# Two adds per chunk of a graph layer's base, moved from VectorE to GpSimd

## What was changed

The two adds of each chunk are issued by GpSimd in the function `finish_base`, which waits for the copy of the self product. In GpSimd's stream it stands behind the start of the load of chunk i+2, and ahead of that of chunk i+3. VectorE's two functions go, and its first output waits for the finished base instead.

```diff
         @block.gpsimd
         def _(pool):
+            def finish_base(i):
+
+                pool.wait_ge(self_saved, i + 1)
+                if i == 0:
+                    pool.wait_ge(consts_loaded, 16)
+                nc.gpsimd.tensor_tensor(base[:, chunk_cols(i)], base[:, chunk_cols(i)], x_raw[:, chunk_cols(i)], ALU.add
+                                        ).then_inc(base_has_x, 1)
+                pool.wait_ge(base_has_x, i + 1)
+                rows = by_slab(base[:, chunk_cols(i)])
+                nc.gpsimd.tensor_tensor(rows, rows, bias_rows(0), ALU.add).then_inc(base_ready, 1)
...
                 pool.wait_ge(slab_used, max(PAIR * (i - 2) - 7, 4))
                 pool.dma_start(x_raw[:, chunk_cols(i)], x_rows[i]).then_inc(rows_loaded[i], 16)
+                finish_base(i - 2)
+            finish_base(CHUNKS - 2)
+            finish_base(CHUNKS - 1)
             for i in range(CHUNKS):
                 pool.wait_ge(applied_saved, i + 1)
...
-            def base_plus_x(i):
-                dve.wait_ge(self_saved, i + 1)
-                nc.vector.tensor_tensor(base[:, chunk_cols(i)], base[:, chunk_cols(i)], x_raw[:, chunk_cols(i)], ALU.add
-                                        ).then_inc(base_has_x, 1)
-
-            def add_base_bias(i):
-                dve.wait_ge(base_has_x, i + 1)
-                if i == 0:
-                    dve.wait_ge(consts_loaded, 16)
-                rows = by_slab(base[:, chunk_cols(i)])
-                nc.vector.tensor_tensor(rows, rows, bias_rows(0), ALU.add).then_inc(base_ready, 1)
-
             def first_output(c):
 
                 dve.wait_ge(applied, c + 1)
+                dve.wait_ge(base_ready, c + 1)
...
-                        if u == 13 and b in (3, 5):
-                            base_plus_x((b - 3) // 2)
-                        if u == 13 and b in (4, 6):
-                            add_base_bias((b - 4) // 2)
...
-                        if slab == 22:
-                            base_plus_x(2)
-                        if slab == 23:
-                            add_base_bias(2)
...
-                        if slab == 14:
-                            base_plus_x(c)
-                        if slab == 15:
-                            add_base_bias(c)
```

## What the kernel has to compute

```python
h = jnp.maximum(_layernorm(x), 0.0)
x = x + (h @ W_self.T + (adj @ h) @ W_neigh.T + b)     # first layer
h = jnp.maximum(_layernorm(x), 0.0)
g = jax.nn.relu(jnp.matmul(adj, jnp.matmul(h, W1)) + b1)
g = jax.nn.relu(jnp.matmul(adj, jnp.matmul(g, W2)) + b2)
out = x + g
```

## Baseline

| | before |
|---|---|
| time, median of 3 runs | 2180.39 us (2179.93 to 2180.75) |
| profiled execution: its own time, its span | 2180.3 us, 2178.5 us |
| TensorE busy | 2164.9 us (99%) |
| VectorE busy | 1662.8 us (76%) |
| ScalarE busy | 1418.8 us (65%) |
| GpSimd busy | 18.4 us (1%) |
| granted TensorE clock | 1.00 |
| stage 80 to 120 us: PE, VectorE, ScalarE busy of 40 us | 40.00, 37.09, 35.25 us |
| same stage: DMA engines' busy share, GB/s | 0.96, 364 |

### One profiled run, no edit

One profiled execution on the slowest core, in us unless ns is written; L12 is line 12 of the kernel. 1 busy time (PEld: TensorE's weight loads), 2 busy tenths in 40 slices (PEclk: granted clock), 3 DMA queues, 4 the chain that ended last, 5 costly groups with the idle time before them and its releaser, 6 DMA issues.

```text
span 2178.5 us, 27282 instructions
## 1 busy us (share of the span) xinstructions
PE 2164.9 (99%) x9820; PEld 1798.1 (83%) x9820; DVE 1662.8 (76%) x1744; ACT 1418.8 (65%) x1552; POOL 18.4 (1%) x40
## 2 busy tenths in 40 slices
PE   8999999999999999999999999999999999999999
PEld 7888888888888888888888888888888888888887
DVE  8998878786776765866878686777786777777799
ACT  8898776675665654655766565666675666656575
POOL 0000000000000000000000000000000000000000
PEclk9999999999999999999999999999999999999999
DMA  9998888686766665766877676767676767778795
GB/s 363 367 360 331 310 309 291 249 305 253 263 253 222 242 231 193 262 239 215 311 275 293 236 293 233 271 266 270 255 294 253 271 249 291 267 271 308 291 362 204
DMA packets 85122, 600.32 MB, mean 276 GB/s; under 512 B 9456, under 2 KB 9712, under 8 KB 14000
## 3 DMA queue, kind: packets, MB, share of 16 engines
q1 hardware_dynamic: 80352, 579.90, 71.8%
q0 software_dynamic: 4688, 19.34, 2.4%
HBM read 590.81 MB, written 8.39 MB: 275 GB/s over the span
## 4 chain that ended last, share of the span: by engine, by line
PE 95%; DVE 2%; ACT 1%; DMA 1%; issue 1%; SPq 0%; DVEq 0%; ACTq 0%
PE lead_acc L873 52%; PE side_acc L873 27%; PE work_ps L873 14%; PE work_ps L815 2%; DVE a_rest L634 1%; DMA a_ring<-in_adj_t 1%; ACT a_high L473 1%; PE side_acc L815 1%; DVE g_rest L638 0%; PE work_ps L808 0%; ACT h_all L430 0%; DVE stats L577 0%; PE lead_acc L889 0%; DVE mean_var L586 0%; DVE x_buf L627 0%
## 5 line engine op out<-in xcount | busy, mean ns | idle before, releaser
L634 DVE TENSOR_TENSOR a_rest<-a_ring,a_high 128x1024 fp32r<-128x1024 f32 x1104 | 1326.0, 1221 | 493.4 <-ACT a_high L473 481.7
L473 ACT ACTIVATE a_high<-a_ring 128x1024 fp32r<-128x1024 f32 x1104 | 1161.4, 1058 | 718.0 <-PE side_acc L873 596.8
L873 PE MATMUL lead_acc<-a_high,g_high 128*128 128x512 f32 x1738 | 540.3, 392 | 3.0 <-DVE g_rest L638 2.5
L873 PE MATMUL lead_acc<-a_rest,g_high 128*128 128x512 f32 x1738 | 535.8, 389 | 0.0
L873 PE MATMUL lead_acc<-a_high,g_rest 128*128 128x512 f32 x1738 | 535.2, 389 | 0.0
L873 PEld LDWEIGHTS lead_acc<-a_rest,g_high 128*128 128x128 f32 x1738 | 326.3, 188 | 68.3
L873 PEld LDWEIGHTS lead_acc<-a_high,g_rest 128*128 128x128 f32 x1738 | 326.3, 188 | 68.0
L873 PEld LDWEIGHTS lead_acc<-a_high,g_high 128*128 128x128 f32 x1738 | 322.4, 188 | 71.6 <-DVE a_rest L634 3.3
L873 PE MATMUL side_acc<-a_high,g_high 128*128 128x512 f32 x896 | 276.4, 390 | 1.4 <-DVE g_rest L638 1.4
L873 PE MATMUL side_acc<-a_high,g_rest 128*128 128x512 f32 x896 | 276.0, 389 | 0.0
L873 PE MATMUL side_acc<-a_rest,g_high 128*128 128x512 f32 x896 | 275.9, 389 | 0.0
(11 more groups left out here) (57 smaller groups left out, 466.0 us busy)
## 6 DMA issues: line engine op xcount, KB each, us to landing
a_ring<-in_adj_t SPq DMA_DIRECT2D x551, 1024.0 KB, 4.9
x_rows<-x_buf POOLq DMA_DIRECT2D x8, 512.0 KB, 5.3
h_all<-in_adj_t POOLq DMA_DIRECT2D x4, 1024.0 KB, 5.9
part<-in_x_rows POOLq DMA_DIRECT2D x7, 512.0 KB, 6.1
out_rows<-o_buf POOLq DMA_DIRECT2D x7, 512.0 KB, 4.0
h_all<-x_rows POOLq DMA_DIRECT2D x6, 512.0 KB, 3.5
a_ring<-in_adj_t SPq DMA_DIRECT2D x2, 512.0 KB, 5.4
part<-in_x_rows SPq DMA_DIRECT2D x2, 256.0 KB, 2.8
```

The lines of the kernel that those rows point to most:

```text
L473: nc.scalar.activation(a_high[:, u % DEPTH], slab_of(blk, u), ACT.Copy).then_inc(high_ready, 1)
L634: rest = nc.vector.tensor_tensor(a_rest[:, u % DEPTH], slab_of(blk, u), a_high[:, u % DEPTH].bitcast(F32), ALU.subtract)
L873: mm = nc.tensor.matmul(acc[:, cols(half)], w[:, g, u], a[:, u % DEPTH, cols(half)], start=opens and u == 0 and (w, a) == (g_high, a_high) ...
```

## Timing with the edit

New time over old: 1.0111, so slower.

| | before | after |
|---|---|---|
| time, median of 5 runs | 2180.39 us (2179.93 to 2180.82) | 2205.33 us (2202.69 to 2208.18) |
| ratio | | 1.0111 (95% interval 1.0101 to 1.0122) |
| profiled execution: its own time, its span | 2180.3 us, 2178.5 us | 2204.02 us, 2202.2 us |
| VectorE busy | 1662.8 us | 1667.8 us |
| a_rest, mean of one | 1221 ns | 1242 ns |

The account below looks back on a forecast made before the run. The prediction took TensorE, busy 2164.9 of 2178.5 us, to bound the kernel. Late loads added 20 us and slow catching up 5 us, less perhaps 1 us from removed adds: 2204 us, range 2190 to 2222.

Parts of the forecast that it names:

- five late loads of about 4 us each: Loads of x, rows 3 to 7, start behind GpSimd's adds; each stalls TensorE about 4 us, 20 us likely, 8 to 26.
- The order: In GpSimd's stream the load waits for the self product's copy and both adds, starting 5.27 us plus two adds later.
- the rows landed in 3.9 instead of 6.1 us: Landing of a load of x: the prediction took about 6.1 us from its issue.
- the prediction's sum: TensorE's stall per held load: 0.36 - 1.16 us plus two adds, 1.6 to 5.2 us.
- Faster loads as the way to no loss at all: Rival: loads of x land in about 3 us, TensorE's slack absorbs the rest, 2179 us; chance of same time 0.08.
- The price of an add, put at 2.4 us: One two-input add on GpSimd: range 1.22 to 3 us; at 2.4 us the stall is 4.0 us.
- catches up slowly: After each late load, statistics and a_rest fill VectorE's next slabs: about 1 us more per load, 5 us.
- The freed places, put at about 1 us: Taking 16 adds of 1.22 us off VectorE gives back perhaps 1 us.

## Review

### Why the prediction was right in its number and only in part in its cause

The prediction gave 2204 us, 2190 to 2222; the kernel took 2205.33 us. That the number came out so well is luck: the largest term, 20 us from late loads, came out far smaller, and a cost that the sum did not have made up for it.

**The main cause, which the prediction didn't have.** The kernel became 24.9 us slower mainly because GpSimd's adds and VectorE's subtractions held one another up: the 1104 subtractions took 22.6 us longer, and TensorE's idle time ahead of the largest group of matmuls rose from 3.0 to 20.5 us. Each GpSimd add reads two tiles in SBUF, the on-chip memory, and so does `a_rest`, the subtraction by which VectorE makes the low part of every slab (128 rows of a block of the matrix) for TensorE; in the trace they take turns. A subtraction that meets an add ends 1.1 us after the add and is recorded with up to 3.4 us instead of 1.22. Two subtractions in a row take 5.47 us beside the two adds of a chunk. In this stage TensorE uses a slab every 1.36 us and has four buffers for each part of one, so it stands still for 1.8 us or more in each pair of blocks in which a chunk's adds are made. Such a pair lasts 26.6 us instead of 24.5, or 28.2 us where TensorE's granted clock behind the wait falls from 2.4 to 1.2 GHz for about 4 us. With all loads put back to their early place and the adds left on GpSimd the kernel took 2204.33 us, 1.0107 of the time before (1.009 to 1.0124): all of the loss that can be told from noise remains, without one late load. With writes of the same length in all in the place of the adds, and the loads early too, it took 2181.14 us, 1.0001 (0.9992 to 1.0011), with no subtraction longer than 1.23 us. The SBUF — State Buffer page of the Trainium skill (section Who interferes with whom) says it so: a VectorE instruction with two SBUF inputs contends with a GpSimd instruction that reads SBUF, not with one that only writes it. The trace agrees: the subtractions last up to 3.4 us beside adds and at most 1.23 us beside fills.

**The step that failed: five late loads of about 4 us each, the main term of 20 us.** GpSimd also starts the loads of x, and the prediction let each start 5.27 us plus two adds later and charged TensorE with that lateness less its slack, all five times and with nothing else in the way. The order was read rightly: the loads did start behind the adds. But with TensorE already held up by the subtractions, late rows made it wait in three of the five pairs only, by 0.5 to 0.7 us; those pairs lasted 27.4 to 27.6 us, about 0.9 us more than one with held subtractions alone. That is under 3 us of the 24.9 us. Two terms were off: the rows landed in 3.9 instead of 6.1 us, and VectorE arrived late at the statistics anyway, because the adds had held it; it waited 5.2 us for all five loads, against 0 before. The two delays run beside each other and don't add up. Putting the loads back changed the time by 1.0 us, inside the noise. In the profiles what this gave back went into the clock: four pairs ran partly at the lower one, where the changed kernel had two.

**The mechanism itself is real.** With the loads held by fills alone, and no add on GpSimd, the kernel took 2218.42 us, 38 us more than before. Behind GpSimd's hold of 6.3 us the load took another 5.5 us to land, VectorE waited 6.1 us and TensorE 4.9 us in a pair, where the prediction's sum, with this hold and this landing, gives 5.0 us; the matmuls then ran at half speed for a while. So the change has two faults, and either can cause a loss by itself. A hold of just the adds' 5.7 us without the adds was not run. Why the load lands in 3.9 us beside the adds, in 5.5 us behind fills and in 6.1 us before stays open: the DMA engines were 83 to 94% busy during such a landing in the first case, 87 to 88% in the second and 95 to 98% in the third, which doesn't tell the first two apart.

**Faster loads as the way to no loss at all.** The prediction's rival let the rows land in about 3 us, so that TensorE's slack would absorb the rest. They landed in 3.9 us, and the kernel was slower all the same, since what held TensorE first was the subtractions.

**The price of an add, put at 2.4 us.** Right: the first add of each chunk takes 2.41 us, just under twice VectorE's 1.22. The second is recorded with 3.27 us; it begins while a subtraction still has about 1.0 us to run, so some 0.9 us of it fits waiting. The ratio of 1.96 that the GPSIMD Engine Reference of the Trainium skill gives (section Performance versus the Vector engine) agrees; but it prices the add alone, and the loss came from what the add did to its neighbour.

**VectorE "catches up slowly", about 1 us more per load.** Not found as such. What came behind a stall was TensorE's slower clock, 1.6 us in a pair, and only in some pairs.

**The freed places, put at about 1 us.** With the adds left out on both engines the kernel took 2181.68 us, 1.0004 (0.9994 to 1.0013): nothing came back. TensorE waited under 10 us for anything in the whole kernel before, half of it at the start.

### What to carry to other kernels

Before work is moved to an idle engine, look at which instructions of the old engine will run beside it and what both read from SBUF: here 45 us of GpSimd adds made VectorE's own subtractions 23 us longer in sum, while 46 us of GpSimd fills cost nothing. Then look at what stands behind the moved work in the new engine's stream, since its DMA starts wait as well. A forecast that hits the number should still be tested by taking its supposed cause away.

### What was not expected of the hardware

An instruction that is held by the other engine showed as a longer instruction, not as idle time: an `a_rest` of 3.42 us with no wait recorded for it, and the second add at 3.27 instead of 2.41 us. The median of all 1104 subtractions (1224 ns) hides it and the mean (1242 instead of 1221 ns) barely tells it; the maximum does.

A wait of TensorE of 1.8 us was followed by about 4 us at the lower clock (1.2 GHz) in some pairs and not in others: with the adds on GpSimd and the loads early, pairs of 26.6 and of 28.2 us took turns. Why was not tested.
